# Relative-position products of two heads from one block-diagonal operand, spread over other rounds, and another order of DMAs, in an eight-core macaron block

## The chip, the cores and the metric

One Trainium2 chip; the program runs on 8 of its cores, each on half of one sequence (256 of 512 tokens), with no exchange between cores. The metric is device time in microseconds of the slowest core. Engines: PE (matrix products), ACT (scalar engine), DVE (vector engine), POOL (GpSimd), SP (it issues DMAs here). Each takes its own instructions in order and waits on semaphores.

## The reference, cut to what matters

```python
x = x + 0.5 * ffn(layernorm(x))      # 8 experts of 352 hidden, best 2 of a softmax gate, and a shared one of 192
x = x + attention(layernorm(x))      # 16 heads of 8
x = x + 0.5 * ffn(layernorm(x))
# attention: logits = q k^T / sqrt(8) + pos, all fp32
# pos[l, m] = q4[l] . rel[m - l], only for |m - l| < 100; elsewhere -1e8
q4 = q_pos.reshape(L, -1, H, HD)
logits = jnp.einsum('lbhd,hmd->lbhm', q4, used)          # rows by relative position
x = jnp.pad(logits, ...).reshape(bh, L + 1, 2 * L - 1)   # skew: row l shifted by l
```

The query rows of `pos` come, by the reference's reshapes, from other tokens than the sequence's own; the kernel loads those as two further tiles ("afar").

## The kernel before, in words

**Jobs.** A core runs three FFN jobs: job 0 for the afar tokens and 100 halo tokens (356 columns), job 1 for its own 256 tokens, job 2 for the same after attention. Jobs 0 and 1 are one list of rounds; a round i has up products of unit u (24 units of up to 128 hidden rows a job; six products of float32r operands split in high and low parts), tanh on ACT, two DVE instructions that make g ("hidden"), a multiplication by the expert's gate on POOL ("weigh"; for units of mixed experts ACT first copies some gate rows, "join"), and PE's "down" product five rounds later. A down needs its unit's weighing, the weighing that of POOL's queue before it.

**Order.** A Python list `STEPS` holds every step of the program; each engine walks it and takes the kinds it knows, in that order. `put` and `spread_out` insert other steps in rounds. Rounds 24 to 47 carry the ups of job 1; downs run to 23 of job 1 after them; then "drain" (ACT copies the job's sum), "back" (transposes), add, norm, and the projections of queries and keys.

**Relative products.** `relr` holds the embeddings, 32 rows for each of 4 heads in a group j (4 copies of 8 dims for the split), 200 columns. `q_afar` holds the queries likewise. A "piece" is two heads for 128 queries: PE multiplies (L1019), ACT copies the 2 x 199 columns into `rl` (L860), whose margins POOL has filled with -1e8 ("pad", L546, L547). Pieces 0 to 7 are query tile 0, pieces 8 to 15 tile 1; `rl` is shared, so pieces 8 to 11 wait until the first half of tile 0 has been written out. SP writes `rl` in halves to HBM (`rel_rows`, L489, 920 KB each) and reads it back along diagonals as `band`, eight DMAs a tile (L499). The score step (DVE, L719) adds `band` to the dot product of queries and keys and takes the row maximum; "low" subtracts it (DVE L727, POOL L560).

**Heads.** 32 steps (2 tiles x 16 heads) of dot, score, low, turn, exp, pv in groups of four. "warm" steps are transposes of the identity (L905) that PE runs in gaps.

Banks 5, 6 and 7 of PSUM serve projections, pieces, transposes in turn (`misc_bank`); a step waits for what held its bank.

Of the kernel before, what the change touches and what calls it, by code (L numbers as in the profile page):

```python
# [12 lines left out]
P = 128  # L13
# [92 lines left out]

SMALL_AT = [0, E, E + 6, E + 6 + NJ, E + 6 + 2 * NJ, E + 6 + 2 * NJ + E * E]
WIDE_AT = [0, NJ * P, 2 * NJ * P] + [2 * NJ * P + i * D for i in range(1, 5)]
# [106 lines left out]


def spread_out(steps, rounds, start, end):

    for i in range(start, end):
        rounds[i] += steps[len(steps) * (i - start) // (end - start):len(steps) * (i + 1 - start) // (end - start)]  # L220


def all_steps():
# [7 lines left out]
    def put(*at):  # L231
        for i, kind in at:
# [13 lines left out]
    afar = combining([("proj", "afar", j) for j in range(NJ)])  # L246
    afar = afar[:-3] + [("piece", 0), ("piece", 1)] + afar[-3:] + [("piece", m) for m in range(2, PAIRS)]
    spread_out(afar, rounds, end + 8, 2 * NU - 2)
    spread_out(combining([("proj", "halo", j) for j in range(NJ)] + [("v", 0)]),
               rounds, 2 * NU - 4, 2 * NU + DOWN_LAG - 2)  # L250
    steps += sum(rounds, [])

    late = [("piece", m) for m in range(PAIRS, 2 * PAIRS)]
    steps += [("drain", 1), ("warm", 2, DOT_BANK), ("back", 1), ("warm", 2, DOT_BANK)] + late[:2] + [("add", 1, t) for t in JOBS[1]] + late[2:4]
    steps += [("stat", 3, t) for t in JOBS[1]] + [("variance", 3)] + late[4:6] + [("rsqrt", 3), ("warm", 4, DOT_BANK)] + late[6:]
    steps += [("scale", 3), ("warm", 2, DOT_BANK), ("turned", 1), ("warm", 4, DOT_BANK)]
# [60 lines left out]
def build_program(nc):  # L317
# [12 lines left out]
    with ExitStack() as ctx:  # L330
# [16 lines left out]

        small = sb("small", [P, SMALL_AT[-1]])
        gate, part, bq, bk, tri = (small[:, c0:c1] for c0, c1 in zip(SMALL_AT, SMALL_AT[1:]))
        tri = tri.rearrange("p (a b) -> p a b", a=E)  # L350
# [3 lines left out]
        bks = sb("bks", [P, NJ]); bq_lo = sb("bq_lo", [P, NJ]); bk_lo = sb("bk_lo", [P, NJ])  # L354
        relr = sb("relr", [P, NJ, RW], F32R)
        ident = sb("ident", [P, P]); mhalf = sb("mhalf", [P, NT])
# [24 lines left out]
        rl = sb("rl", [P, H, QP])  # L381
        rel, rel_rest = (rl[:].rearrange("p h r -> p (h r)")[:, i * NJ * RW:(i + 1) * NJ * RW] for i in range(2))
        sc = [sb("sc0", [P, SC_RING[0], KEY_TILES[0] * P]),
# [70 lines left out]
        def piece_move(m):  # L454
            qt, pair = divmod(m, PAIRS)
            heads = rl[:].rearrange("p (a b g) r -> p a g b r", b=2, g=4)
            return (heads[:, pair // 4, pair % 4, :, QL:QL + NREL],
                    bank[:, misc_bank("piece", m), 0:2 * RW].rearrange("p (t r) -> p t r", t=2)[:, :, 0:NREL])
# [10 lines left out]
        def _(sp):  # L469
# [14 lines left out]
            sp.wait_ge(s_pad, 2)  # L484
            for qt in range(QT):
                for a in range(2):
                    sp.wait_ge(s_rl, qt * PAIRS + 4 * a + 4)
                    dst = bass.AP(scratch.tensor, scratch.offset + qt * QS + 8 * a * QP, [[ROW + 1, P], [1, 8 * QP]])
                    sp.dma_start(dst, rl[:, 8 * a:8 * a + 8, :].rearrange("p h r -> p (h r)")).then_inc(s_rw[qt][a], 16)  # L489
# [16 lines left out]
        def _(pool):  # L506
            nc.gpsimd.memset(mhalf[:], -0.5).then_inc(s_half, 1)

            def fill(qt):
                k0, count = KEYS[qt]  # L510
                for c0, c1 in ((0, k0), (k0 + count, KEY_TILES[qt] * P)):
                    if c0 < c1:
                        nc.gpsimd.memset(sc[qt][:, :, c0:c1], NEG).then_inc(s_fill, 1)

# [42 lines left out]
            def low(n):  # L557
                pool.wait_ge(s_sc, n + 1)
                at = scored(n)
                nc.gpsimd.tensor_tensor(at, at, smax[:, n % SMAX_RING:n % SMAX_RING + 1].broadcast_to(at.shape),  # L560
                                        ALU.subtract).then_inc(s_low[1], 1)

# [23 lines left out]
        def _(dve):  # L586
# [136 lines left out]
            def low(n):  # L723
                if n % 2 == 0:
                    dve.wait_ge(s_sc, n + 1)
                    at = scored(n)
                    nc.vector.tensor_scalar(at, at, smax[:, n % SMAX_RING:n % SMAX_RING + 1], None, ALU.subtract).then_inc(s_low[0], 1)  # L727

# [19 lines left out]
            def relr_steps(i):  # L748
# [18 lines left out]
        def _(act):  # L767
# [19 lines left out]
            def relr_steps(i):  # L787
                if i == 0:
                    act.wait_ge(s_rel, 16)
                    nc.scalar.copy(relr[:].rearrange("p j r -> p (j r)"), rel).then_inc(s_relr, 1)  # L790
                if i == 1:
# [70 lines left out]
            def exp(n):  # L862
# [3 lines left out]
                act.wait_ge(s_t, n + 1)  # L866
                nc.scalar.activation(pT[:, n % PT_RING, 0:w], bank[:, TURN_BANK + n % 2, 0:w], ACT.Exp).then_inc(s_pT, 1)  # L867

# [19 lines left out]
        def _(pe):  # L888
# [13 lines left out]

            def warm(count, b):
                for _ in range(count):
# [106 lines left out]
            def piece(i):  # L1011
                b = free_bank("piece", i)
                qt, pair = divmod(i, PAIRS)
                j, row = 2 * (pair // 4), pair % 4
                r = slice(32 * row, 32 * row + 32)
                pe.wait_ge(s_relr, 3)
                pe.wait_ge(s_qk, PROJS.index(("proj", "afar", j + 1)) + 1)
                for a in range(2):
# [138 lines left out]
```

## Time and profile before

| | us |
|---|---|
| median of 3 runs (200.09 to 202.99) | 200.63 |
| the profiled execution | 199.32 |
| its span, slowest core (core 1) | 197.5 |
| the eight cores' spans | 193.7 to 197.5 |
| PE busy | 170.1 (86%) |
| DVE busy | 116.6 (59%) |
| ACT busy | 94.1 (48%) |
| POOL busy | 87.1 (44%) |

Times in rows are us from the start of the span, on core 1. In a timeline row the first number is the start, the second how long (from the first start to the last end where several are merged, xN), then engine, line, operation, `out<-in` tiles and shapes, and in brackets the idle time of that engine ahead and who ended it. SPq is SP's queue, where only the issue is shown. In rows of the chain of waits stand start, length and what held the chain. `g`, `th`, `weight`, `rl`, `band` are the tiles named above; `weight` holds gates in the jobs and scores of the second tile in attention. PE's ends are modelled, so neighbours overlap.

### The profile page before, as it was taken

Reading aid. Unit: us, or ns where it says so; the run is one execution under the profiler, and the core shown is the slowest. Engines: PE = TensorE matmul, PEld = TensorE weight load, DVE = VectorE, ACT = ScalarE, POOL = GpSimd, SP = SyncE. Lnnn points to the kernel's source line nnn. Section 1 sums busy time; section 2 is a strip of 40 time slices with the busy share of each in tenths; the row PEclk is TensorE's granted clock in tenths of the full one; section 3 lists DMA queues with packets and bytes.
Section 4 is the critical chain, followed back from the end, with each engine's and each line's share of the span. In section 5 each row is a group of like instructions: output and inputs, shape, how many; then the busy total and the mean of one; then the engine's idle time right before and its main releaser. Section 6 shows DMA issues by size and latency. Waiting matters only on the chain.

```text
span 197.5 us, 3375 instructions; the slowest of 8 cores (193.7 to 197.5 us)
## 1 busy us (share of the span) xinstructions
PE 170.1 (86%) x1070; PEld 136.9 (69%) x1070; DVE 116.6 (59%) x348; ACT 94.1 (48%) x235; POOL 87.1 (44%) x117
## 2 busy tenths in 40 slices
PE   0397999999999998999799699809996989999993
PEld 0295988788887987888576456406674668899981
DVE  1427887868986687664542684017543137866760
ACT  2246376555653455778467743302543314554440
POOL 3283389565899464544130063006312010666560
PEclk9999999999999999999997975555597999999999
DMA  4999800000000000005599959950000000000000
GB/s 96 224 312 320 300 24 0 3 0 0 2 3 0 0 3 0 0 2 237 180 134 130 324 106 123 123 53 2 3 0 0 5 0 0 3 0 0 0 5 28
DMA packets 9362, 13.56 MB, mean 69 GB/s; under 512 B 1152, under 2 KB 7808, under 8 KB 9344
## 3 DMA queue, kind: packets, MB, share of 16 engines
q1 hardware_dynamic: 9056, 13.23, 30.2%
q8 instruction: 9, 0.15, 0.4%
q10 hardware_dynamic: 288, 0.11, 0.2%
q14 instruction: 9, 0.07, 0.1%
HBM read 9.44 MB, written 3.90 MB: 68 GB/s over the span
## 4 chain that ended last, share of the span: by engine, by line
PE 60%; DMA 16%; DVE 8%; SPq 5%; ACT 4%; issue 4%; POOL 1%; DVEq 0%; ACTq 0%; POOLq 0%
PE bank L977 16%; PE bank L940 9%; PE bank L941 9%; PE bank L944 8%; DMA band<-rel_rows 7%; DMA rel_rows<-rl 6%; DMA band<-w_in 4%; PE bank L1053 4%; PE bank L959 3%; PE bank L1075 2%; SPq L499 2%; PE bank L1019 2%; DVE xn L612 2%; PE bank L1001 1%; DVE hs L669 1%
## 5 line engine op out<-in xcount | busy, mean ns | idle before, releaser
L539 POOL TENSOR_TENSOR g<-g,weight 128x256 f32<-128x256 f32 (+1 forms) x66 | 52.9, 821 | 45.1 <-ACT weight L823 22.2
L940 PE MATMUL bank<-xhi,w_hi 128*128 128x256 f32 (+1 forms) x144 | 57.9, 402 | 2.9 <-DVE g L683 1.0
L801 ACT ACTIVATE th<-bank 128x256 f32<-128x256 f32 (+1 forms) x72 | 29.6, 412 | 40.3 <-PE bank L944 35.4
L977 PE MATMUL bank<-g,w 128*128 128x256 f32 (+1 forms) x144 | 46.9, 413 | 1.0 <-POOL g L539 0.9
L669 DVE SCALAR_TENSOR_TENSOR hs<-th,bank 128x256 f32<-128x256 f32 (+1 forms) x72 | 32.5, 452 | 20.5 <-ACT th L801 20.3
L941 PE MATMUL bank<-xhi,w_lo 128*128 128x256 f32 (+1 forms) x144 | 44.5, 309 | 0.0
L944 PE MATMUL bank<-xlo,w_hi 128*128 128x256 f32 (+1 forms) x144 | 44.4, 308 | 0.0
L940 PEld LDWEIGHTS bank<-xhi,w_hi 128*128 128x128 f32 x144 | 28.4, 197 | 8.8 <-DVE g L683 2.5
L683 DVE TENSOR_TENSOR g<-hs,bank 128x256 f32<-128x256 f32 (+1 forms) x66 | 30.1, 456 | 6.5
L941 PEld LDWEIGHTS bank<-xhi,w_lo 128*128 128x128 f32 x144 | 28.7, 199 | 3.4 <-issue 0.2
L944 PEld LDWEIGHTS bank<-xlo,w_hi 128*128 128x128 f32 x144 | 28.4, 197 | 0.1
L867 ACT ACTIVATE g<-bank 128x256 f32<-128x256 f32 (+1 forms) x32 | 13.4, 438 | 24.7 <-PE bank L1053 23.8
L977 PEld LDWEIGHTS bank<-g,w 128*128 128x128 f32 x144 | 22.4, 189 | 3.0 <-POOL g L539 1.9
L719 DVE CUSTOM_DVE_ANT_0 weight<-bank,band 128x328 f32<-128x328 f32 x16 | 7.4, 496 | 15.7 <-DMA band<-rel_rows 9.8
L560 POOL TENSOR_TENSOR weight<-weight,smax 128x328 f32<-128x328 f32 x8 | 6.5, 814 | 19.3 <-DVE smax L719 19.3
L526 POOL TENSOR_TENSOR rstd<-ve,mhalf 128x3 f32<-128x3 f32 (+2 forms) x6 | 4.2, 705 | 20.3 <-DVE ve L603 20.3
L1040 PE MATMUL bank<-k,q 32*128 32x228 f32 (+1 forms) x32 | 6.5, 518 | 7.0 <-DVE smax L719 6.9
L560 POOL TENSOR_TENSOR sc<-sc,smax 128x228 f32<-128x228 f32 x8 | 4.8, 594 | 16.0 <-DVE smax L719 16.0
L1075 PE MATMUL bank<-g,v 128*32 128x128 f32 (+1 forms) x160 | 11.2, 358 | 0.2 <-ACT g L867 0.2
L917 PE MATMUL bank<-ident,xn 128*128 128x128 f32 x7 | 2.0, 372 | 10.4 <-DVE xn L612 10.4
L775 ACT CAST w_hi<-band 128x384 fp32r<-128x384 f32 (+3 forms) x16 | 7.8, 508 | 6.5 <-DMA band<-w_in 6.3
L1040 PEld LDWEIGHTS bank<-k,q 32*128 32x128 f32 x32 | 3.4, 245 | 10.1 <-issue 7.2
(96 smaller groups left out, 237.6 us busy)
## 6 DMA issues: line engine op xcount, KB each, us to landing
rel_rows<-rl SPq DMA_DIRECT2D x4, 920.0 KB, 7.7
band<-rel_rows SPq DMA_DIRECT2D x9, 215.0 KB, 9.5
band<-w_in SPq DMA_DIRECT2D x10, 192.0 KB, 6.7
w<-w_in SPq DMA_DIRECT2D x2, 384.0 KB, 8.3
wide<-wide_in SPq DMA_DIRECT2D x1, 768.0 KB, 12.0
band<-w_in SPq DMA_DIRECT2D x2, 256.0 KB, 8.0
w<-w_in SPq DMA_DIRECT2D x1, 512.0 KB, 9.7
band<-w_in SPq DMA_DIRECT2D x2, 224.0 KB, 9.0
```

The costliest lines, as they stand in the source:

```text
L539: nc.gpsimd.tensor_tensor(gc[0:m, at, 0:w], g[0:m, n % G_RING, 0:w], weight[0:m, UNITS[u][0][0], 0:w], ALU.mult).then_inc(s_gc, 1)
L560: nc.gpsimd.tensor_tensor(at, at, smax[:, n % SMAX_RING:n % SMAX_RING + 1].broadcast_to(at.shape), ALU.subtract).then_inc(s_low[1], 1)
L669: nc.vector.scalar_tensor_tensor(hs[0:m, n % 2, 0:w], th[0:m, n % TH_RING, 0:w], 1.0, bank[0:m, b1, c1:c1 + w], ALU.add, ALU.mult).then_in ...
L683: nc.vector.tensor_tensor(to, hs[0:m, n % 2, 0:w], h3, ALU.mult).then_inc(s_g, 1)
L801: nc.scalar.activation(th[0:m, n % TH_RING, 0:w], bank[0:m, b1, c1:c1 + w], ACT.Tanh, scale=0.5).then_inc(s_th, 1)
L867: nc.scalar.activation(pT[:, n % PT_RING, 0:w], bank[:, TURN_BANK + n % 2, 0:w], ACT.Exp).then_inc(s_pT, 1)
L940: mm(out, hi_w[:, cols], hi_x, start=True, stop=False)
L941: mm(out, lo_w[:, cols], hi_x, start=False, stop=False)
L944: ins = mm(out, hi_w[:, cols], lo_x, start=False, stop=True)
L977: mm(bank[:, Y_BANK, 0:w], w2[0:m, u, :], hidden, start=(u == 0), stop=(u == NU - 1)).then_inc(s_y, 1)
L1040: mm(bank[:, DOT_BANK + row, 0:count], q[r, j, qt * P:(qt + 1) * P], k[r, j, k0:k0 + count], start=True, stop=True).then_inc(s_s, 1)
L1075: ins = mm(bank[VW * row:VW * (row + 1), O_BANK[part], j * P:(j + 1) * P], v[0:m, kt, n % H, :], pT[0:m, n % PT_RING, kt * P:(kt + 1) * P] ...
```

## The change

Each piece becomes one product over all 128 rows of a group: `relr` gets four variants a group, in each of which the rows of three heads are zero, and two neighbouring variants (400 columns) are the moving operand. ACT's first and second step and DVE's third now make the split embeddings in spare space of `rl`; four DVE steps (rounds 22 to 25) multiply them by a row mask, and the pad waits for all seven. A piece needs one group's projection, not two. Ten pieces stand in job 1's rounds and two between its last downs, four after the drain (before: eight and eight). Halo projections 0 and 1 leave the rounds; warm transposes stand between the last downs. The norm of job 0's result, its transposes and first projection come one round earlier. Joins of the later units come one round earlier. SP issues write (1,0) before the reads of tile 0 and write (1,1) before those of tile 1. Scores are kept negated, so that "low" is a multiply and add with the maximum (POOL: tensor_scalar) and exp takes scale -1.

```diff
-        for ahead in (3, 0):
+        for ahead in (4, 3, 0):
...
-                if ahead and len(UNITS[down_u]) > 1:
+                if ahead == (4 if down_u > NU // 2 else 3) and len(UNITS[down_u]) > 1:
                     steps.append(("join", down_j, down_u))
...
+FIRST_PIECES, LATE_PIECES = 10, 12
...
-        (16, ("relr", 0)), (18, ("relr", 1)), (20, ("relr", 2)), (26, ("pad",)))
+        (16, ("relr", 0)), (18, ("relr", 1)), (20, ("relr", 2)), *[(22 + i, ("relr", 3 + i)) for i in range(4)], (26, ("pad",)))
...
-        *[(end + 2, ("stat", 2, t)) for t in NORMS[2]], (end + 3, ("variance", 2)), (end + 5, ("rsqrt", 2)),
-        (end + 6, ("scale", 2)), (end + 7, ("turned", 0)))
+        *[(end + 2, ("stat", 2, t)) for t in NORMS[2]], (end + 2, ("variance", 2)), (end + 4, ("rsqrt", 2)),
+        (end + 4, ("scale", 2)), (end + 6, ("turned", 0)))
...
+    afar = combining([("proj", "afar", j) for j in range(NJ)]) + [("piece", m) for m in range(FIRST_PIECES)]
+    spread_out(afar, rounds, end + 7, 2 * NU)
+    spread_out(combining([("proj", "halo", j) for j in range(NJ)] + [("v", 0)]), rounds, 2 * NU - 1, 2 * NU + DOWN_LAG - 1)
+    spread_out([("piece", m) for m in range(FIRST_PIECES, LATE_PIECES)], rounds, 2 * NU + 1, 2 * NU + DOWN_LAG)
+    for i in range(2 * NU, 2 * NU + DOWN_LAG):
+        rounds[i].append(("warm", 2, DOT_BANK, 2 * NU - 3))
...
+            write(0, 0)
+            write(0, 1)
+            write(1, 0)
+            read(0)
+            write(1, 1)
+            read(1)
...
-                pool.wait_ge(s_relr, 3)
+                pool.wait_ge(s_relr, 7)
                 nc.gpsimd.memset(rl[:, :, 0:QL], NEG).then_inc(s_pad, 1)
...
+                if i > 2:
+                    row = i - 3
+                    dve.wait_ge(s_relr, 3)
+                    nc.vector.tensor_scalar(relr[:, :, row, :], rel_split.rearrange("p (j r) -> p j r", j=NJ), rows_of[:, row:row + 1],
+                                            None, ALU.mult).then_inc(s_relr, 1)
...
-                j, row = 2 * (pair // 4), pair % 4
-                r = slice(32 * row, 32 * row + 32)
-                pe.wait_ge(s_relr, 3)
-                pe.wait_ge(s_qk, PROJS.index(("proj", "afar", j + 1)) + 1)
-                for a in range(2):
-                    ins = mm(bank[:, b, a * RW:(a + 1) * RW], q_afar[r, j + a, qt * P:(qt + 1) * P], relr[r, j + a, :], start=True,
-                             stop=True)
-                ins.then_inc(s_r, 1)
+                j, row = pair // 2, 2 * (pair % 2)
+                pe.wait_ge(s_relr, 7)
+                pe.wait_ge(s_qk, PROJS.index(("proj", "afar", j)) + 1)
+                mm(bank[:, b, 0:2 * RW], q_afar[:, j, qt * P:(qt + 1) * P], relr[:, j, row:row + 2, :], start=True,
+                   stop=True).then_inc(s_r, 1)
```

DVE around the end of job 0, from the hidden step of its unit 21 on; of before:

```order
L669 SCALAR_TENSOR_TENSOR hs<-th,bank 128x356
L683 TENSOR_TENSOR g<-hs,bank 128x356
L669 SCALAR_TENSOR_TENSOR hs<-th,bank 64x356
L681 SCALAR_TENSOR_TENSOR g<-hs,bank 64x356
L669 SCALAR_TENSOR_TENSOR hs<-th,bank 128x256
L681 SCALAR_TENSOR_TENSOR g<-hs,bank 128x256
L669 SCALAR_TENSOR_TENSOR hs<-th,bank 128x256
L683 TENSOR_TENSOR g<-hs,bank 128x256
```

and of the change:

```order
L680 SCALAR_TENSOR_TENSOR hs<-th,bank 128x356
L694 TENSOR_TENSOR g<-hs,bank 128x356
L773 TENSOR_SCALAR relr<-rl,small 128x4x200
L680 SCALAR_TENSOR_TENSOR hs<-th,bank 64x356
L692 SCALAR_TENSOR_TENSOR g<-hs,bank 64x356
L773 TENSOR_SCALAR relr<-rl,small 128x4x200
L680 SCALAR_TENSOR_TENSOR hs<-th,bank 128x256
L692 SCALAR_TENSOR_TENSOR g<-hs,bank 128x256
L773 TENSOR_SCALAR relr<-rl,small 128x4x200
L680 SCALAR_TENSOR_TENSOR hs<-th,bank 128x256
L694 TENSOR_TENSOR g<-hs,bank 128x256
L773 TENSOR_SCALAR relr<-rl,small 128x4x200
```

One masking step follows each of four hidden steps: of units 22 and 23 of job 0, and 0 and 1 of job 1.

POOL in the same place, the same in both but for line numbers; of the change (unit 20's and 21's weighing, the two pads, a clear of `band`, unit 22's weighing):

```order
L551 TENSOR_TENSOR g<-g,weight 128x356 x2
L558 MEMSET rl 128x16x16
L559 MEMSET rl 128x16x15
L567 MEMSET band 128x752
L551 TENSOR_TENSOR g<-g,weight 128x356
```

What moved is not the order but what the first MEMSET of `rl` waits for: the last of the four masking steps, in place of the third `relr` step.

ACT at the end of job 1, from the tanh of its last unit on; of the change (`weight<-weight` is the join of unit 22, `rl<-bank` piece copies, `hi` and `lo` a projection's two halves):

```order
L817 ACTIVATE th<-bank 64x256
L839 COPY weight<-weight 32x256
L876 COPY rl<-bank 128x2x199 x2
L865 ACTIVATE hi<-bank,bks 128x100
L867 ACTIVATE lo<-bank,bk_lo,small 128x100
...
L876 COPY rl<-bank 128x2x199 x2
L843 COPY yT<-bank 128x256
```

The pair hi and lo stands there four times. Before, two of the four halo pairs and no piece copy stood between that tanh and the drain (`yT`), and the join stood behind the first of those pairs.

## Rows read from the trace of the kernel before

**Rows 1.** The page: shares of the chain that ended last.
```profile
PE 60%; DMA 16%; DVE 8%; SPq 5%; ACT 4%; issue 4%; POOL 1%; DVEq 0%; ACTq 0%; POOLq 0%
```

**Rows 2.** The chain of waits in order of time: start, length, what.
```profile
103.64 11.47 DMA rel_rows<-rl
```

**Rows 3.** Timeline: first scores of the two tiles, last products between.
```profile
112.88 0.39 DVE L719 CUSTOM_DVE_ANT_0 sc<-bank,band 128x228 f32<-128x228 f32 x1
...
127.15 0.66 PE L1075 MATMUL bank<-g,v 100*32 100x128 f32 x8
132.49 0.50 DVE L719 CUSTOM_DVE_ANT_0 weight<-bank,band 128x328 f32<-128x328 f32 x1 [9.81 <-DMA band<-rel_rows]
```

**Rows 4.** Timeline of SP's queue: issues of row writes and band reads.
```profile
88.62 4.31 SPq L489 DMA_DIRECT2D rel_rows<-rl  x2
96.28 5.08 SPq L499 DMA_DIRECT2D band<-rel_rows  x8
101.53 2.43 SPq L489 DMA_DIRECT2D rel_rows<-rl  x2
115.19 5.00 SPq L499 DMA_DIRECT2D band<-rel_rows  x8
```

**Rows 5.** Stretches: length, busy of PE to POOL, clock, DMA share, GB/s.
```profile
89.00:89.50 0.50, 0.50 (x6) 0.40 (x6) 0.42 (x2) 0.12 (x1) 0.23 (x1) 1.00 0.35 147
97.50:98.00 0.50, 0.50 (x3) 0.24 (x2) 0.00 (x0) 0.00 (x0) 0.00 (x0) 1.00 0.26 54
```

**Rows 6.** The chain of waits: rounds of job 1, down and piece.
```profile
85.58 0.43 PE bank L977 x2
86.72 0.43 PE bank L977 x2
...
88.46 0.43 PE bank L977 x2
...
93.56 0.43 PE bank L977 x2
```

**Rows 7.** Timeline: POOL's root, PE's down behind it, transposes of normed rows.
```profile
71.60 0.85 POOL L526 TENSOR_TENSOR rstd<-ve,mhalf 128x3 f32<-128x3 f32 x1 [1.94 <-DVE ve L603]
73.20 0.70 PE L977 MATMUL bank<-g,w 128*128 128x256 f32 x2
76.13 0.52 PE L993 MATMUL bank<-ident,xn 128*128 128x128 f32 x3 [0.88 <-DVE xn L612]
```

**Rows 8.** Timeline of ACT: piece copies, a halo pair, the join.
```profile
89.38 0.89 ACT L860 COPY rl<-bank 128x398 f32<-128x398 f32 x2 [0.44 <-PE bank L1019]
94.81 0.35 ACT L849 ACTIVATE hi<-bank,bks 128x100 fp32r<-128x100 f32 x1 [0.77 <-DVE k L698]
95.51 0.40 ACT L823 COPY weight<-weight 32x256 f32<-32x256 f32 x1
```

**Rows 9.** Timeline (last row: chain of waits): DVE, POOL and PE at job 0's end.
```profile
54.34 1.05 DVE L758 SCALAR_TENSOR_TENSOR relr<-relr,small,rl 128x800 fp32r<-128x800 f32 x1
...
58.62 0.31 POOL L546 MEMSET rl<- 128x256 f32 x1
...
59.80 0.94 POOL L539 TENSOR_TENSOR g<-g,weight 128x356 f32<-128x356 f32 x1
60.21 0.42 DVE L669 SCALAR_TENSOR_TENSOR hs<-th,bank 128x256 f32<-128x256 f32 x1 [0.58 <-ACT th L801]
...
62.30 0.60 PE bank L977 x2
```

**Rows 10.** Line 727: DVE's one-source form by shape, min/median/max ns.
```profile
L727 DVE TENSOR_SCALAR sc<-sc,smax x8: 332/336/338, 113.5 to 122.4; 128x228 f32<-128x228 f32 x8
L727 DVE TENSOR_SCALAR weight<-weight,smax x8: 386/388/389, 133.3 to 148.0; 128x328 f32<-128x328 f32 x8
```

**Rows 11.** Stretches as in rows 5: pauses of PE and the clock behind.
```profile
102.50:106.00 3.50, 3.50 (x17) 3.02 (x14) 0.02 (x1) 1.84 (x5) 0.00 (x0) 0.53 1.16 122
...
148.50:150.50 2.00, 0.07 (x2) 0.03 (x1) 1.01 (x5) 0.15 (x1) 0.98 (x2) 1.00 0.00 0
150.50:153.50 3.00, 2.99 (x21) 2.24 (x22) 0.29 (x1) 1.42 (x4) 0.00 (x0) 0.50 0.00 0
```

More of the change, by code:

```diff
@@ L105 @@
 VW = 32
-SMALL_AT = [0, E, E + 6, E + 6 + NJ, E + 6 + 2 * NJ, E + 6 + 2 * NJ + E * E]
+SMALL_WIDTHS = (E, 6, NJ, NJ, E * E, 4)
+SMALL_AT = [sum(SMALL_WIDTHS[:i]) for i in range(len(SMALL_WIDTHS) + 1)]
 WIDE_AT = [0, NJ * P, 2 * NJ * P] + [2 * NJ * P + i * D for i in range(1, 5)]
@@ L242, in all_steps @@
     put((end - 1, ("drain", 0)), (end, ("back", 0)), *[(end + 1, ("add", 0, t)) for t in JOBS[0]],
-        *[(end + 2, ("stat", 2, t)) for t in NORMS[2]], (end + 3, ("variance", 2)), (end + 5, ("rsqrt", 2)),
-        (end + 6, ("scale", 2)), (end + 7, ("turned", 0)))
[L246 to L250, printed above, removed]
+        *[(end + 2, ("stat", 2, t)) for t in NORMS[2]], (end + 2, ("variance", 2)), (end + 4, ("rsqrt", 2)),
[6 more added lines that the diff above has]
+        rounds[i].append(("warm", 2, DOT_BANK, 2 * NU - 3))
     steps += sum(rounds, [])
-    late = [("piece", m) for m in range(PAIRS, 2 * PAIRS)]
-    steps += [("drain", 1), ("warm", 2, DOT_BANK), ("back", 1), ("warm", 2, DOT_BANK)] + late[:2] + [("add", 1, t) for t in JOBS[1]] + late[2:4]
-    steps += [("stat", 3, t) for t in JOBS[1]] + [("variance", 3)] + late[4:6] + [("rsqrt", 3), ("warm", 4, DOT_BANK)] + late[6:]
+    late = [("piece", m) for m in range(LATE_PIECES, 2 * PAIRS)]
+    steps += [("drain", 1), ("warm", 2, DOT_BANK), ("back", 1), ("warm", 3, DOT_BANK)] + late[:2] + [("add", 1, t) for t in JOBS[1]]
+    steps += [("stat", 3, t) for t in JOBS[1]] + [("variance", 3), ("warm", 3, DOT_BANK)] + late[2:] + [("rsqrt", 3), ("warm", 6, DOT_BANK)]
     steps += [("scale", 3), ("warm", 2, DOT_BANK), ("turned", 1), ("warm", 4, DOT_BANK)]
@@ L348, in build_program @@
         small = sb("small", [P, SMALL_AT[-1]])
-        gate, part, bq, bk, tri = (small[:, c0:c1] for c0, c1 in zip(SMALL_AT, SMALL_AT[1:]))
+        gate, part, bq, bk, tri, rows_of = (small[:, c0:c1] for c0, c1 in zip(SMALL_AT, SMALL_AT[1:]))
         tri = tri.rearrange("p (a b) -> p a b", a=E)
@@ L381, in build_program @@
         rl = sb("rl", [P, H, QP])
-        rel, rel_rest = (rl[:].rearrange("p h r -> p (h r)")[:, i * NJ * RW:(i + 1) * NJ * RW] for i in range(2))
+        rel, rel_rest, rel_high, rel_split = (rl[:].rearrange("p h r -> p (h r)")[:, i * NJ * RW:(i + 1) * NJ * RW] for i in range(4))
         sc = [sb("sc0", [P, SC_RING[0], KEY_TILES[0] * P]),
@@ L454, in piece_move @@
         def piece_move(m):
-            qt, pair = divmod(m, PAIRS)
-            heads = rl[:].rearrange("p (a b g) r -> p a g b r", b=2, g=4)
-            return (heads[:, pair // 4, pair % 4, :, QL:QL + NREL],
+            pair = m % PAIRS
+            return (rl[:, 2 * pair:2 * pair + 2, QL:QL + NREL],
                     bank[:, misc_bank("piece", m), 0:2 * RW].rearrange("p (t r) -> p t r", t=2)[:, :, 0:NREL])
@@ L484, in _, with write, read @@
             sp.wait_ge(s_pad, 2)
-            for qt in range(QT):
-                for a in range(2):
-                    sp.wait_ge(s_rl, qt * PAIRS + 4 * a + 4)
-                    dst = bass.AP(scratch.tensor, scratch.offset + qt * QS + 8 * a * QP, [[ROW + 1, P], [1, 8 * QP]])
-                    sp.dma_start(dst, rl[:, 8 * a:8 * a + 8, :].rearrange("p h r -> p (h r)")).then_inc(s_rw[qt][a], 16)
+            def write(qt, a):
+                sp.wait_ge(s_rl, qt * PAIRS + 4 * a + 4)
+                dst = bass.AP(scratch.tensor, scratch.offset + qt * QS + 8 * a * QP, [[ROW + 1, P], [1, 8 * QP]])
+                sp.dma_start(dst, rl[:, 8 * a:8 * a + 8, :].rearrange("p h r -> p (h r)")).then_inc(s_rw[qt][a], 16)
+            def read(qt):
                 sp.wait_ge(s_neg, len(CLEAR_AT))
@@ L512, in fill @@
                     if c0 < c1:
-                        nc.gpsimd.memset(sc[qt][:, :, c0:c1], NEG).then_inc(s_fill, 1)
+                        nc.gpsimd.memset(sc[qt][:, :, c0:c1], -NEG).then_inc(s_fill, 1)
             fill(0)
@@ L559, in low @@
                 at = scored(n)
-                nc.gpsimd.tensor_tensor(at, at, smax[:, n % SMAX_RING:n % SMAX_RING + 1].broadcast_to(at.shape),
-                                        ALU.subtract).then_inc(s_low[1], 1)
+                nc.gpsimd.tensor_scalar(at, at, -1.0, smax[:, n % SMAX_RING:n % SMAX_RING + 1], ALU.mult, ALU.add).then_inc(s_low[1], 1)
             pool.wait_ge(s_half, 1)
@@ L726, in low @@
                     at = scored(n)
-                    nc.vector.tensor_scalar(at, at, smax[:, n % SMAX_RING:n % SMAX_RING + 1], None, ALU.subtract).then_inc(s_low[0], 1)
+                    nc.vector.tensor_scalar(at, at, -1.0, smax[:, n % SMAX_RING:n % SMAX_RING + 1], ALU.mult,
+                                            ALU.add).then_inc(s_low[0], 1)
             def onorm(qt, j0, j1):
@@ L789, in relr_steps @@
                     act.wait_ge(s_rel, 16)
-                    nc.scalar.copy(relr[:].rearrange("p j r -> p (j r)"), rel).then_inc(s_relr, 1)
+                    nc.scalar.copy(rel_high.bitcast(F32R), rel).then_inc(s_relr, 1)
                 if i == 1:
@@ L866, in exp @@
                 act.wait_ge(s_t, n + 1)
-                nc.scalar.activation(pT[:, n % PT_RING, 0:w], bank[:, TURN_BANK + n % 2, 0:w], ACT.Exp).then_inc(s_pT, 1)
+                nc.scalar.activation(pT[:, n % PT_RING, 0:w], bank[:, TURN_BANK + n % 2, 0:w], ACT.Exp, scale=-1.0).then_inc(s_pT, 1)
             def keep(qt, j0, j1):
@@ L901, in free_bank, with warm @@
                 return b
-            def warm(count, b):
+            def warm(count, b, hidden_done=0):
+                if hidden_done:
+                    pe.wait_ge(s_g, hidden_done)
                 for _ in range(count):
```

11 lines of the change are left out of this document (5 added, 6 removed).

## The prediction

> **What bounds the kernel now.** I read the page's shares of the chain first, then the chain of waits in order of time, then the timelines of the engines where the chain leaves them. The chain is 60% PE and 16% DMA [rows 1]: the FFN jobs are PE's, and one DMA stretch is everybody's. In order of time that stretch opens with a write of band rows that takes 11.47 us from issue to landing [rows 2]. DVE says the same from its side: the first score of the first query tile starts at 112.88 us, that of the second at 132.49 after 9.81 us idle, released by the DMA into `band`; PE has ended the first tile's products at 127.8 and has nothing to do [rows 3]. So the end of the kernel is the arrival of band 1 plus 65 us of work, and an edit ahead of it counts only by what it does to that arrival.
>
> SP's queue shows what the arrival is made of [rows 4]. Write (0,1) is issued at about 92.6 and landed by 96.28, when the eight reads of band 0 begin to be issued. Writes (1,0) and (1,1) follow at 101.53 and 103.64; the last is landed at 115.19, though a write alone takes 3.7 us (92.6 to 96.28): the queue serves in order of issue. Band 1 is read from 115.19 and usable at 132.49. The arrival is 96.28 + 18.9 + 17.3.
>
> **The change, part by part.**
>
> *Writes and reads.* Write (1,0) is now issued ahead of the reads of band 0. The same bytes go through the same queue; but its chain starts when the copy of piece 11 is done (call it T1), no longer when write (0,1) has landed. One thing is won: a write's first bytes move 0.7 us after the issue (88.62 to about 89.3), a read's 1.4 us (96.28 to about 97.7) [rows 4, 5], and the reads' start is now hidden behind the write. Arrival = T1 + 18.2 + 17.3, and break-even is T1 = 97.0.
>
> *T1, with the end of job 0 left where it was.*
> (a) A round of job 1 with nothing beside it takes 1.14 us, one with a pair of pieces 1.74 [rows 6]: 0.60 a pair, 2.4 for four. The new piece is one product of 400 columns on all rows, which the trace does not have. Its bounds: six up products of 256 columns take the round less the down's 0.43, 0.71 or 0.12 each, so 0.18 for 400; and a down's two passes over 256 columns, 0.43 [rows 6]. I take 0.18, the row of the same operand type. Eight stand in the rounds: 1.45, so 0.9 saved. Halo projections 0 and 1 leave these rounds, 0.25 each by their columns: 0.5 saved.
> (b) PE waits for the normed rows of job 0 (until 76.13, about 1 us) and, until 73.20, 0.36 us for a weighing that stands on POOL behind the reciprocal root [rows 7]. The transposes move one round back, the root moves ahead of weighing 5. The root waits for the variance (its 71.60 less the hidden step that now follows it, 0.9) and takes 0.85: weighing 5 ends near 72.3, about 0.9 after PE comes to its down, where PE lost 1.4 in the two waits. The first projection moves up with the transposes into the slack. 0.6 saved.
> The last up ended at 93.56 [rows 6]: now 91.55.
> (c) Behind it ACT has the longer list: tanh and join at 0.4, four copies at 0.45, four halo pairs at 0.70 (94.81 to 95.51) [rows 8], 5.4 us. PE's own, six downs at 0.43, ten warm transposes, halos and pieces, is 5.3 and runs beside it.
> (d) Piece 11 stands behind the last down on PE, and its copy ends the list: 0.3. T1 = 97.25, arrival 132.75: **+0.3 us**. The bounds are 95.5 and 99.5 (pieces at 0.43).
> Band 0 lands at T1 + 0.7 + 2.4 + 12.1 + 1 (a write's 2.4 and the reads' 12.1 out of [rows 4]), 113.5; the first tile then takes its 15 us and still ends before band 1. So the later first score costs nothing while band 1 bounds.
>
> *The block-diagonal operand and POOL.* DVE gets four tensor_scalar of 800 columns in rounds 22 to 25, and the two pad memsets on POOL now wait for the last. Behind the pad in POOL's queue stand a clear and the weighing of job 0's unit 22, and PE's down of unit 22 waits for that. DVE was free 0.58 us before 60.21 and then did unit 1 of job 1 [rows 9]; back to back that unit would end at 59.6 + 0.87 = 60.5, so the fourth new instruction ends at 60.5 + 4x. The nearest rows for x are the one-source tensor_scalar at 228 and 328 columns, 336 and 388 ns [rows 10]: 0.52 ns a column, 0.63 at 800, 0.6 with the start of one under the end of the other. The other bound is the two-source form at 800 columns, 1.05 [rows 9]. I take 0.6: 62.9. Then pads and clear 1.18 (58.62 to 59.80) and the weighing 0.9 [rows 9]: 65.0. PE was at that down at 62.30 [rows 9]. **Stall 2.7 us**; 4.5 with x = 1.05, 2.2 with x = 0.47. PE's queue is in order, job 1 is PE's, and T1 moves with it.
>
> The skill speaks for the low bound: the Trainium skill, VectorE: DVE Perf Modes, section on the tier table, gives an SBUF-to-SBUF tensor_scalar in fp32 the double rate; the rows at 228 and 328 columns agree. The two-source form stays at single rate there, as 1.05 us at 800 columns shows.
>
> *PE's clock.* From 148.5 to 150.5 PE is nearly idle, and from 150.5 to 153.5 the granted clock is 0.50, the lower of its levels; from 102.5 to 106, behind thin work, it is 0.53 [rows 11]. After the 1 us pause at 75 it stays full. A pause of 2.7 us where PE bounds should be answered in the same way: 3 to 3.5 us at half speed cost 1.5 to 1.75. Between 0 and 1.75 I take **1.2 us**. The Trainium skill, TensorE: Matmul & The Clock Gate, section on oscillation, has PE restart cold after waiting for an operand; by that the term would be its upper end.
>
> *At nothing.* The added warm transposes behind the drain hide under the root and the scaling; if the clock no longer falls at 102.5, projections come sooner and the first tile waits for band 0 all the same. Joins one round ahead let POOL start earlier where PE does not wait for it; the one at the end of job 1 is inside (c). Negated scores keep the number of instructions, and POOL's step works beside DVE's and PE's dots. Behind the arrival nothing changes.
>
> **Sum:** 0.3 + 2.7 + 1.2 = +4.2 us. The profiled execution took 199.32, which gives 203.5; it lay 1.3 below the median of 200.63, which gives 204.8. Forecast 204.2.
>
> **The rivals.**
> 1. *No clock drop*, since full-rate work surrounds the pause: +3.0, 203.0. Chance 0.14.
> 2. *Dearer new instructions*: x = 1.05 adds 1.8, or pieces at 0.43 add 2: 206.0 to 206.2. For it: the output type is new for this instruction. Chance 0.16.
> 3. *The wait is covered*, POOL being late at the pad anyway; only the chain of the bands is left: +0.3, 200.5. Against it: POOL has its weighings done at 58.6, 4 us before. Chance 0.18.
> 4. *The other side, faster.* ACT's copies keep up with PE and piece 11 is early. T1 95.5 makes the arrival 131.0: 199.1 without the POOL wait. It decides where T1, the wait included, is under 97.0; a gain of 2% also needs reads that move faster without writes behind them. Against it: ACT's list of 5.4 us. Chance 0.12.
>
> **Numbers.** Forecast 0.40, rivals as above. About 2% (4.0 us: 196.6 and 204.6) is what a measurement can tell from no change. The forecast's own spread is 202.5 to 205.7 (x and the clock), half of it above 204.6: with rival 2, slower is 0.36. Faster than 196.6 is 0.06 of rival 4, and 0.58 lies within. The range 199.6 to 206.1 leaves out part of 4 and the top of 2.
>
> **What the changed profile would show.** On POOL the pad memsets after some 4 us idle, released by DVE; on PE a pause of near 3 us before the down of job 0's unit 22, released by POOL, and some 3 us of granted clock at 0.5 behind it. On SP three writes, the third near 101 us, the reads of band 0 right behind. On DVE a wait for the band before the first tile's first score and again 6 to 9 us before the second's. The forecast is wrong if the pads start by 60 us, if write (1,0) is issued before 97, or if the second tile's first score does not wait for DMA.

## The result, and the profile after

| | before | after |
|---|---|---|
| median of 4 runs, us | 201.4 (200.09 to 202.99) | 209.39 (208.57 to 209.62) |
| the profiled execution | 199.32 | 209.49 |
| its cores' spans | 193.7 to 197.5 | 197.8 to 207.7 |

The ratio is 1.042 [1.037, 1.046]: slower by 8.0 us between these medians and by 8.4 by the ratio, where 204.2 and at most 206.1 were forecast. The direction and the chain of waits were right; the price was half of the true one, and the term for PE's clock is the step that failed. In the experiments below, executions in which one die ran slower than the other at a lower clock, or that took over 1.5% longer than the fastest, are left out of times and ratios.

The new profile's chain gives DMA the same share as in [rows 1] and more to the waits of the issuing side and to POOL:

```profile
PE 54%; DMA 16%; DVE 9%; SPq 8%; issue 6%; POOL 3%; ACT 3%; DVEq 0%; ACTq 0%; POOLq 0%
```

The answer to [rows 9] is the timeline of core 2, the slowest. Columns are as in the timelines ahead of the prediction.

```profile
58.64 0.63 DVE L773 TENSOR_SCALAR relr<-rl,small 128x800 fp32r<-128x800 f32 x1
...
60.24 0.62 DVE L773 TENSOR_SCALAR relr<-rl,small 128x800 fp32r<-128x800 f32 x1
...
63.04 0.63 DVE L773 TENSOR_SCALAR relr<-rl,small 128x800 fp32r<-128x800 f32 x1
...
63.73 0.31 POOL L558 MEMSET rl<- 128x256 f32 x1 [4.95 <-DVE relr L773]
...
64.91 0.94 POOL L551 TENSOR_TENSOR g<-g,weight 128x356 f32<-128x356 f32 x1
...
65.91 0.96 PE L995 MATMUL bank<-g,w 128*128 128x356 f32 x1 [2.56 <-POOL g L551]
...
80.64 0.70 PE L995 MATMUL bank<-g,w 128*128 128x256 f32 x2 [0.42 <-POOL g L551]
82.89 0.52 PE L1011 MATMUL bank<-ident,xn 128*128 128x128 f32 x3 [0.18 <-ACT weight L831]
```

This is the forecast chain: each masking instruction takes 0.63 us, POOL is idle for 4.95 us until the last of them has ended, then come the pad and the weighing, and PE pauses for 2.56 us ahead of the down product of unit 22. It is so on all eight cores (2.55 to 2.57).

What comes behind the pause isn't the same on all eight. These are 2 us stretches of core 2: length, busy time of PE, PEld, DVE, ACT and POOL with their counts, then the granted clock.

```profile
62.00:64.00 2.00, 1.35 (x9) 0.93 (x7) 1.89 (x5) 0.77 (x2) 0.27 (x2) 1.00 0.00 0
64.00:66.00 2.00, 0.10 (x1) 0.10 (x1) 1.17 (x3) 0.00 (x0) 2.00 (x5) 0.89 0.00 0
66.00:68.00 2.00, 2.00 (x6) 1.49 (x7) 0.00 (x0) 0.00 (x0) 2.00 (x4) 0.50 0.00 0
...
72.00:74.00 2.00, 2.00 (x10) 1.78 (x9) 0.84 (x2) 0.28 (x1) 0.00 (x0) 0.50 0.00 0
74.00:76.00 2.00, 2.00 (x10) 1.82 (x10) 0.81 (x3) 0.39 (x1) 0.00 (x0) 0.55 0.00 0
76.00:78.00 2.00, 2.00 (x16) 1.89 (x15) 1.65 (x8) 1.17 (x3) 0.00 (x0) 1.00 0.00 0
```

And the same of core 1:

```profile
62.00:64.00 2.00, 0.39 (x4) 0.18 (x2) 1.80 (x5) 0.38 (x1) 1.21 (x4) 1.00 0.00 0
64.00:66.00 2.00, 1.04 (x5) 0.83 (x6) 0.42 (x1) 0.00 (x0) 2.00 (x4) 1.00 0.00 0
66.00:68.00 2.00, 2.00 (x13) 1.37 (x12) 0.84 (x2) 0.84 (x2) 2.00 (x4) 1.00 0.00 0
```

Core 2 runs at 1.2 GHz from 66 to nearly 76 us with a PE that has work all the time; core 1 stays at 2.4 GHz. Cores 0, 2, 4, 6 and 7 fell, cores 1, 3 and 5 didn't; before the change no core fell between 56 and 86 us. The cost can be read, as PE does the same work on every core from that down product to the first transpose of job 0's normed rows: 12.70 us on each of cores 1, 3 and 5; 15.56, 16.98, 15.71, 15.60 and 16.88 on cores 0, 2, 4, 6 and 7. So a fall costs **2.9 to 4.3 us**, and the metric takes the core that has most of it.

The end still hangs on band 1. On core 1, to be held against [rows 3, 4]:

```profile
90.89 10.88 SPq L492 DMA_DIRECT2D rel_rows<-rl  x3
101.89 5.99 SPq L504 DMA_DIRECT2D band<-rel_rows  x8
107.92 0.58 SPq L492 DMA_DIRECT2D rel_rows<-rl  x1
118.11 0.40 DVE L730 CUSTOM_DVE_ANT_0 sc<-bank,band 128x228 f32<-128x228 f32 x1 [3.03 <-DMA band<-rel_rows]
120.16 5.00 SPq L504 DMA_DIRECT2D band<-rel_rows  x8
137.69 0.50 DVE L730 CUSTOM_DVE_ANT_0 weight<-bank,band 128x328 f32<-128x328 f32 x1 [8.94 <-DMA band<-rel_rows]
```

Three writes stand ahead of the first reads, the first tile's score waits for its band too, and the second tile's starts 5.2 us later than before on this core and at 142.13 on core 2. Before, the eight cores had it between 130.64 and 132.49.

### The profile page after: what moved, and what is told of

Its sections match the earlier page's. It is cut to its first block, busy times and chain, and to the rows that moved or that the text cites. A ratio compares the mean times of both kernels' runs of the same rounds, so it can differ in the third digit from the quotient of the medians.

```text
span 207.7 us, 3379 instructions; the slowest of 8 cores (197.8 to 207.7 us)
## 1 busy us (share of the span) xinstructions
PE 173.0 (83%) x1070; PEld 140.5 (68%) x1070; DVE 119.4 (57%) x352; ACT 93.7 (45%) x235; POOL 84.5 (41%) x117
## 4 chain that ended last, share of the span: by engine, by line
PE 54%; DMA 16%; DVE 9%; SPq 8%; issue 6%; POOL 3%; ACT 3%; DVEq 0%; ACTq 0%; POOLq 0%
PE bank L995 15%; PE bank L958 8%; PE bank L959 7%; PE bank L962 7%; DMA band<-rel_rows 6%; DMA rel_rows<-rl 6%; SPq L504 5%; DMA band<-w_in 4%; PE bank L1068 4%; PE bank L1090 2%; PE bank L977 2%; POOL g L551 2%; DVE g L694 2%; DVE hs L680 2%; PE bank L1019 1%
## 5 line engine op out<-in xcount | busy, mean ns | idle before, releaser
L995 PE MATMUL bank<-g,w 128*128 128x256 f32 (+1 forms) x144 | 49.4, 430 | 3.1 <-POOL g L551 3.0
L959 PE MATMUL bank<-xhi,w_lo 128*128 128x256 f32 (+1 forms) x144 | 45.6, 317 | 0.0
L962 PE MATMUL bank<-xlo,w_hi 128*128 128x256 f32 (+1 forms) x144 | 45.5, 316 | 0.0
L958 PEld LDWEIGHTS bank<-xhi,w_hi 128*128 128x128 f32 x144 | 29.5, 205 | 10.5 <-DVE g L694 3.4
L959 PEld LDWEIGHTS bank<-xhi,w_lo 128*128 128x128 f32 x144 | 29.7, 206 | 3.2 <-issue 0.4
L962 PEld LDWEIGHTS bank<-xlo,w_hi 128*128 128x128 f32 x144 | 29.5, 205 | 0.1
L995 PEld LDWEIGHTS bank<-g,w 128*128 128x128 f32 x144 | 23.3, 197 | 4.9 <-POOL g L551 3.9
L1055 PE MATMUL bank<-k,q 32*128 32x228 f32 (+1 forms) x32 | 6.5, 490 | 11.6 <-DVE smax L730 11.5
L572 POOL TENSOR_SCALAR weight<-weight,smax 128x328 f32<-128x328 f32 x8 | 4.9, 614 | 20.3 <-DVE smax L730 20.3
L572 POOL TENSOR_SCALAR sc<-sc,smax 128x228 f32<-128x228 f32 x8 | 3.8, 476 | 19.1 <-DVE smax L730 19.1
L977 PE MATMUL bank<-ident,spread 128*128 128x128 f32 x56 | 10.6, 284 | 0.0
## 6 DMA issues: line engine op xcount, KB each, us to landing
wide<-wide_in SPq DMA_DIRECT2D x1, 768.0 KB, 12.2
```

The costliest lines, as they stand in the source:

```text
L958: mm(out, hi_w[:, cols], hi_x, start=True, stop=False)
L959: mm(out, lo_w[:, cols], hi_x, start=False, stop=False)
L962: ins = mm(out, hi_w[:, cols], lo_x, start=False, stop=True)
L977: ins = nc.tensor.transpose(bank[:, b, i * P:(i + 1) * P], comb[:, i, e:e + 1].broadcast_to([P, P]), ident[:])
L995: mm(bank[:, Y_BANK, 0:w], w2[0:m, u, :], hidden, start=(u == 0), stop=(u == NU - 1)).then_inc(s_y, 1)
L1055: mm(bank[:, DOT_BANK + row, 0:count], q[r, j, qt * P:(qt + 1) * P], k[r, j, k0:k0 + count], start=True, stop=True).then_inc(s_s, 1)
```

## Experiments

Ratios are to the kernel before on the same chip, with the 95% interval. The first 55 us of an execution differ by about 3 us between cores in every kernel here, so traces are compared from a common point of the program behind that.

### The pause taken away: a_pad, a_order, a_both

```diff
-... *[(22 + i, ("relr", 3 + i)) for i in range(4)], (26, ("pad",)))     # a_pad, a_both
+... *[(22 + i, ("relr", 3 + i)) for i in range(4)], (36, ("pad",)))
```
```diff
             write(0, 1)                                                 # a_order, a_both
-            write(1, 0)
             read(0)
+            write(1, 0)
             write(1, 1)
```

> The changed kernel with one edit: the clearing of the padded columns, which in the changed kernel waits on POOL for the last masking and holds back the weighing of unit 22, stands ten rounds later in POOL's list. Theory A (the pause of about 2.6 us that PE makes before the down product of unit 22, and the half clock that follows it on five of eight cores, are the loss): the weighing starts near 60, PE has no pause there, no core falls to half clock between 60 and 80, the first transposition of the second job's tail starts 3 us earlier on every core and 5 to 6 us earlier on the cores that had fallen; the second tile's first score near 134, time about 201 to 202. Theory B (the new order on SP is the loss, the pause is hidden behind the wait for the band): the time stays at 208 to 209.5, although the pause is gone.

> The changed kernel with SP's old order: the read of band 0 is issued before the first row write of the second tile. Theory A (pause and clock are the loss): read 0 is issued some 3 us earlier, as soon as the second row write of the first tile has landed and no longer when piece 11 is copied; the second row write moves through the same queues no earlier, so the second tile's first score starts 3 us earlier too, time about 206; cores 0, 2, 4, 6 and 7 still fall to half clock at 66 to 75. Theory B (the new order is the whole loss): time about 200 to 201. Theory C (the order costs nothing, since the writes and not the reads fill the queues): 209.

> The changed kernel with both edits, the clearing of the padded columns ten rounds later and SP's old order. If pause and order add up (theory A), the second tile's first score starts near 131 and the time is 199 to 200, that is level with the kernel before or up to 1% below it, since the saving of the shorter pieces in the rounds is then all that is left of the change. If only one of the two is the loss, the time equals that of the run which undoes this one. If something else in the change costs (theory D: dearer masked operands or wider copies), it stays above 202.

Measured: **a_pad 202.92, 1.006 [1.002, 1.010]**; a_order 209.71, 1.037 [1.026, 1.048]; **a_both 201.14, 1.0005 [0.995, 1.006]**. Theory A holds for a_pad and a_both, though each takes some 1 us more than it said.

Where the pad stands decides alone over 3.6 of the 4.2 points. In a_pad no core is at half clock between 24 and 100 us; core 1 in the stretches where the changed kernel paused:

```profile
62.00:64.00 2.00, 2.00 (x14) 1.64 (x13) 1.83 (x5) 0.43 (x2) 0.00 (x0) 1.00 0.00 0
64.00:66.00 2.00, 2.00 (x12) 1.40 (x12) 1.79 (x5) 1.14 (x3) 1.50 (x2) 1.00 0.00 0
```

The masking itself goes on in it at the same time and price, so the four instructions on DVE cost nothing that can be seen; what cost was the wait that another queue had for them. a_order takes what its theory C said and is not told from the changed kernel, its interval being 2 points wide. My 206 for it rested on 3 us that the old order would win; counted from the transposes of job 0's normed rows, as the mean of the eight cores, the second tile's first score comes only 1.2 us sooner. Nor were the cores that fell the same: here they were 0 to 3, 5 and 6, six of eight. a_pad against a_both sizes the order better: 0.6%, 1.1 us. Their traces agree. Counted from the transposes of job 0's normed rows, as means of eight cores, the reads of band 0 are issued at 24.2 us in a_pad and at 21.2 in a_both; from there to the second tile's first score it is 35.7 and 37.1. The new order starts the reads 3.0 us later, when piece 11 is copied, and wins back 1.4 behind that.

### The pause filled: a_warm

```diff
+    down = rounds[NU + 3].index(("down", 0, NU - 2))
+    rounds[NU + 3].insert(down, ("warm", 24, MISC_BANK + 1, NU))     # waits until DVE has made unit 23
```

> The changed kernel with 24 transpositions more on PE, whose results nobody uses, placed just ahead of the down product of unit 22, where PE makes its pause of about 2.6 us: they fill the pause and leave the wait for POOL as it is. If the half clock after the pause is what the prediction missed, no core falls below full clock at 66 to 75, the tail of the second job starts on all cores near 77.7, as on cores 1, 3 and 5 of the changed kernel, and the time is 204.5 to 205.5. If the half clock is hidden and the wait alone is the loss, the time stays at 209; if the added transpositions outlast the pause, it is up to 1 us more than these.

Measured: **204.19, 1.014 [1.005, 1.024]**. The time is 0.3 us below the expected range, and the ratio is 2.8 points below the changed kernel's. Core 2, timeline and stretches:

```profile
61.89 2.78 PE L925 MATMUL bank<-ident 128*128 128x128 f32 x24
...
64.63 0.87 PE L997 MATMUL bank<-g,w 128*128 128x356 f32 x2
```
```profile
64.00:66.00 2.00, 2.00 (x15) 1.57 (x12) 0.10 (x1) 0.00 (x0) 2.00 (x4) 1.00 0.00 0
66.00:68.00 2.00, 2.00 (x12) 1.35 (x11) 0.84 (x2) 0.84 (x3) 2.00 (x4) 1.00 0.00 0
```

The down product comes no sooner (64.44 to 65.94 on the eight cores, against 62.39 on core 1 of a_pad): the wait is still there. But no core falls, and from it to the transposes all eight take 12.70 to 12.72 us, the time of the cores that hadn't fallen. So the fall is a loss of its own, 2.8% or 5.5 us by the ratios, with an interval about 2 points wide, and not a shadow of the wait. By the traces it was 4.3 us on the slowest core.

### The same two in the kernel before: b_mask, b_maskwarm

```diff
+                if i > 2:                                            # DVE steps in rounds 22 to 25
...
+                    nc.vector.tensor_scalar(spare[:, :, i - 3, :], rel_rest..., part[:, 3:4], None, ALU.mult)
...
-                pool.wait_ge(s_relr, 3)                              # the pad
+                pool.wait_ge(s_relr, 7)
```

> The kernel before with the four masking operations of the changed kernel added on VectorE, into a buffer that nobody reads, and with POOL's clearing of the padded columns waiting for them; nothing else of the change. Theory A (pause and clock are most of the loss, whatever the pieces do): PE pauses 2 to 3 us ahead of the down product of unit 22, half or more of the cores fall to half clock for 7 to 10 us, time 206 to 209. Theory B (the changed kernel needs its pieces in the rounds for the loss, since they thin out PE's work): the pause alone costs at most 2 us, no core falls, time 201 to 203.5.

> The kernel before with the four masking operations and POOL's wait for them, as in b_mask, and 24 transpositions on PE in the pause ahead of the down product of unit 22, whose results nobody uses. b_mask was 3.2% slower than the kernel before. Theory A (of that, 2 to 2.5 us are the wait itself and the rest, some 4 us, is the half clock behind the pause): no core falls to half clock between 60 and 80, and the time is 1.0 to 1.6% above the kernel before, 202.5 to 204. Theory B (the wait is the whole of it): still 3.2% above. Theory C (the clock is the whole of it and the wait is made good later, in the slack ahead of the normed rows of job 0): within 0.5% of the kernel before.

Measured: **b_mask 207.56, 1.032 [1.026, 1.038]; b_maskwarm 204.07, 1.015 [1.004, 1.026]**. Nothing of the new pieces, orders or operands is in these kernels, and three quarters of the loss is there: theory A in both. (Both also take over the changed kernel's `dynamic_dma_scratch_size=4096`, which no run has alone.) In b_mask the pause is 2.5 us on all cores again. Cores 0, 1 and 4 don't fall and take 14.11 us from the down product to the transposes; the others take 15.64 to 17.22. Core 7:

```profile
63.93 1.55 PE L981 MATMUL bank<-g,w 128*128 128x356 f32 x2 [2.52 <-POOL g L539]
```
```profile
62.00:64.00 2.00, 0.07 (x1) 0.07 (x1) 1.20 (x4) 0.00 (x0) 2.00 (x5) 0.91 0.00 0
64.00:66.00 2.00, 2.00 (x6) 1.49 (x7) 0.00 (x0) 0.00 (x0) 2.00 (x4) 0.50 0.00 0
```

and core 1, with the same pause a little earlier:

```profile
62.44 0.87 PE L981 MATMUL bank<-g,w 128*128 128x356 f32 x2 [2.53 <-POOL g L539]
```
```profile
60.00:62.00 2.00, 0.00 (x0) 0.00 (x0) 1.72 (x5) 0.38 (x1) 1.73 (x4) 1.00 0.00 0
62.00:64.00 2.00, 1.56 (x9) 1.21 (x9) 0.00 (x0) 0.00 (x0) 2.00 (x4) 1.00 0.00 0
```

Equal pauses, opposite answers; what decides which core falls stays open. The falls of b_mask are shorter than those of the changed kernel: 3.4 us at 1.2 GHz on cores 5 and 6, which costs them 1.5 and 1.6 us against the three that didn't fall, and 6.8 us on cores 2, 3 and 7, which costs 3.0 to 3.1. With the filling, no core falls between 60 and 80, and the ratio is 1.7 points, or 3.4 us, below that of b_mask.

### The new order in the kernel before: b_order

The diff is that of SP's list, applied to the old kernel the other way round.

> The kernel before with one edit: SP's new order, the first row write of the second tile ahead of the read of band 0. Theory A (the order costs only what piece 11 is late for, a_pad against a_both having shown 0.6%): in the kernel before piece 11 is copied some 5 us after the second row write of the first tile has landed, so read 0 is issued near 101, the second tile's first score starts 3 to 5 us later, time 204 to 206. Theory B (the row write that is already through by then shortens the wait for band 1 by as much as read 0 is late): time 200.5 to 202.

Measured: **204.53, 1.018 [1.014, 1.023]**. Theory A holds. On core 1 the reads of band 0 are issued at 100.09 (96.28 before) and the second tile's first score starts at 136.27 (132.49). The old kernel copies piece 11 later: from job 0's last transposes ("back") to the first read it is 36.4 us in the mean of the cores, in a_pad 33.5. So the same order costs it more.

### The wait for the band itself: b_split, a_split, b_early, a_bsplit

All kernels so far leave the 9 us wait of [rows 3] alone. These cut each band read in two, eight heads each, and issue a half when its own row write has landed.

```diff
-                for written in s_rw[qt]:
-                    sp.wait_ge(written, 16)
+                sp.wait_ge(s_rw[qt][half], 16)
...
-                if h == 0:
-                    dve.wait_ge(s_sk[qt], 16 * (P // GROUP))
+                if h % 8 == 0:                                       # b_early: at h == 0, for both halves
+                    dve.wait_ge(s_sk[qt][h // 8], 16 * (P // GROUP))
...
+            write(0, 0); write(0, 1); read(0, 0); read(0, 1)         # a_split: write(1, 0) ahead of read(0, 0)
+            write(1, 0); write(1, 1); read(1, 0); read(1, 1)
```

> The kernel before with the two band reads cut in halves of eight heads each, every half with a semaphore of its own, and the scores waiting for a half and no longer for the whole; the order of the first writes and reads stays. Theory A (the end hangs on the arrival of the first data of band 1): the first eight heads' scores of the second tile start near 124 and those of heads 8 to 15 near 133, PE isn't idle from 128 to 132, and the time is 4 to 7 us shorter, 194 to 197.5. Theory B (what matters is the arrival of the last data, as the second eight heads wait for it as before): the first of these scores start early and the end moves by 2 us or less, 199 to 201. Theory C (16 more transfers on SP fill the queues): slower than 202.

> The changed kernel with the clearing of the padded columns ten rounds later, and with the same halved band reads; the order is the new one (first row write of the second tile ahead of band 0), and the first half of band 1 waits for that write alone. Theory A (the new order pays once band 1 is read in halves, since its first half no longer waits for the last row write): the first eight heads' scores of the second tile start near 125, the others near 134, time 194 to 197. Theory B (halves of band 0 and the last row write hold the first half of band 1 back): the first scores start at 128 or later, 198 to 201. Theory C (no gain from halves at all): 202 to 203, as without them.

> b_split with one thing taken back: the band reads are still cut in halves and each half is still issued when its own row write has landed, but the first score of a tile again waits for both halves. Theory A (the 5% come from the earlier issue of the first half, 4.3 us for band 0 and 5.7 us for band 1 on core 1): all of band 1 is there near 122.7, the first score of the second tile starts within 1 us of b_split's, and the time is 190 to 192. Theory B (they come from the scores that start on half a band): the first score of the second tile starts at 128 or later and the time is 196 to 200.

> The changed kernel with the clearing of the padded columns ten rounds later, SP's old order, and halved band reads as in b_split. Theory A (what is left of the change, the pieces and projections in the rounds, saves about as much as its tail costs): as b_split, 190 to 191.5. Theory B (with the band out of the way PE's work bounds, so that the shorter pieces now count): 188 to 189.5. Theory C (the longer tail ahead of the first attention products counts now): 192 to 193.

Measured: **b_split 190.28, 0.950 [0.944, 0.956]**; a_split 192.6, 0.960 [0.955, 0.965]; b_early 192.53, 0.959 [0.945, 0.974]; a_bsplit 190.47 and 191.9, 0.952 [0.936, 0.967]. b_split and a_split are faster than any of their theories had it, b_early is 0.5 us above the range of its theory A, and a_bsplit agrees with its own. b_split, core 1:

```profile
87.59 4.31 SPq L488 DMA_DIRECT2D rel_rows<-rl  x2
92.00 8.34 SPq L499 DMA_DIRECT2D band<-rel_rows  x16
100.49 2.72 SPq L488 DMA_DIRECT2D rel_rows<-rl  x2
109.45 8.09 SPq L499 DMA_DIRECT2D band<-rel_rows  x16
...
124.39 0.50 DVE L728 CUSTOM_DVE_ANT_0 weight<-bank,band 128x328 f32<-128x328 f32 x1 [2.02 <-PE bank L1049]
```

Against [rows 4] the first reads of band 0 are issued 4.3 us earlier, in the time in which the second row write is still on its way, and those of band 1 5.7 us earlier. The second tile's first score starts 8.1 us earlier and is released by PE, no longer by a DMA. (Of each of these, 1.0 us is core 1's own earlier start in this execution. Counted from the transposes of job 0's normed rows, as means of the eight cores, the three are 3.2, 5.9 and 8.8 us.) In b_early it starts at 123.73 with the same releaser, though it waits for all 16 reads; on four of the eight cores (up to 125.01) the DMA comes last. Counted in the same way it is 7.8 us earlier than before, and the reads of band 1 are issued 5.8 earlier. So most of the 5% goes with the earlier issue; scoring on half a band adds at most some 1%, within the intervals. A good part of the old wait was thereby not bytes, but reads that stood back until a write of other heads' rows had landed. What is left open is the other 2.0 us of b_early, by which the reads of band 1 are also shorter from issue to first score: no run has halved reads that are issued late, so the earlier issue isn't parted from the smaller transfers.

The saving is 10 us where the score comes 8.8 earlier. From that score to the end core 1 takes 63.9 us, and took 65.0 before; its granted clock stays at 0.50 until near 131.8 us, and stayed there until near 143.7 before and fell once more at 150.5 [rows 11]. Whether the clock is the reason isn't shown.

a_bsplit isn't told from b_split: with the pad out of the way and the wait for the band gone, what is left of the change shows no worth either way, within intervals of over 3 points.

## Why the prediction was wrong

**The step that failed: the term for PE's clock.** It was put at 1.2 us, with 1.75 as its bound. Measured: 2.9 to 4.3 us on each core that fell, 4.3 on the slowest. It was sized from a stretch of [rows 11] in which PE was at half clock for 3 us; here it was 6.8 us on cores 0, 4 and 6 and 10.2 on cores 2 and 7. (In b_mask two cores had 3.4 us and lost 1.5 and 1.6: the price of a microsecond at half clock was right, its length wasn't.) That row was taken behind a nearly idle stretch in attention, and nothing in it said that the length carries over; the bound came from one instance and was no bound. The Trainium skill, TensorE: Matmul & The Clock Gate, section on oscillation, reckons a fall's cost as the time at the low clock times one half. On core 2 the rows show some 10 us, which gives 5.1 against 4.3 measured. Of the difference 0.3 was slack: ahead of the down that waits for the weighing behind the root, core 2 idles 0.42 us (the row at 80.64 above) and core 1 0.72. Another 0.2 lies ahead of the work: the clock fell at 65.6, and the down product started at 65.91. The last 0.3 I can't place. My use of the same section, that it makes the term its upper end, went further than the section: the waits of its example are 3 to 5 us, the pause here is 2.6. The runs show that this was enough on some cores and not on others. And it carried over the same wrong length.

**A metric that takes the slowest core.** A cost that hits five of eight cores by unequal amounts counts at its largest. The eight spans of the changed kernel's profiled execution are 10 us apart, those before 4. In the prediction the fall was one number for all cores.

**POOL's wait: right.** 0.6 a masking instruction (0.63), a pause of 2.7 us (2.56), weighing over at 65.0 (64.9 on core 1, 65.85 on core 2). By ratios the wait alone costs 0.8% in the changed kernel (a_warm less a_pad) and 1.5% in the old one: 1.6 and 3.0 us around the 2.6 of the traces.

**T1, the order and the tail: too small by about 1 us.** Forecast +0.3, measured 0.6% in a_pad, 1.2 us. (By the traces, the second tile's first score comes 1.8 us later in a_pad than before, counted from job 0's last transposes, as means of eight cores.) Each new piece takes 0.18 as chosen. The last up ends 1.5 us earlier counted from job 0's last transposes ("back"; 26.5 instead of 28.0 on core 1 of a_both), where 2.0 were forecast. From its end to the end of piece 11's copy it is 6.5 us instead of 5.7, and that length is PE's, not ACT's, as the timeline of a_both shows on core 1, where the last up ends at 93.04:

```profile
97.34 0.49 ACT L876 COPY rl<-bank 128x398 f32<-128x398 f32 x1
97.90 0.70 PE L995 MATMUL bank<-g,w 64*128 64x256 f32 x2
98.53 0.45 PE L1035 MATMUL bank<-relr,q_afar 128*128 128x400 f32 x1
99.09 0.49 ACT L876 COPY rl<-bank 128x398 f32<-128x398 f32 x1 [1.26 <-PE bank L1035]
```

ACT waits 1.26 us for piece 11. PE needs 5.9 us up to there, where I had added its products to 5.3 and called them hidden. Arrival from T1 was forecast at 35.5; from the issue of the first read, which on core 1 of a_pad is 0.45 us behind the end of piece 11's copy (98.88 and 99.33), it is 35.7 in the mean of a_pad's cores.

**What was costed at nothing** stayed so: the masking on DVE (a_pad keeps it), the later first score (it waits 1.9 to 3.5 us for its band in the changed kernel and a_pad, without effect on the end), the added warm transposes. Seven of the eight cores fall to half clock behind 98 us in the kernel before, core 1 at 102.5 [rows 11]; in the changed kernel no core falls between 77 and 117, and the end doesn't show it, as the prediction had it. Joins, negated scores and the transposes were not run by themselves; a_both, which has them all, is level with the kernel before within 0.6%.

**The sum:** 2.6 (wait) + 4.3 (clock, slowest core), both by rows, + 1.2 (order and tail, by a_pad's ratio) = 8.1, against 8.0 between medians and 8.4 by the ratio. The rivals: no clock drop was wrong on five cores and right on three; dearer instructions were wrong; the covered wait and the faster outcome were wrong. None of them held 209, since none had a dearer clock than the forecast's bound.

## What to carry to other kernels

Before a step is put behind a new wait on an in-order queue, look at what else stands behind it: the pad's own result wasn't needed for ten more rounds, and moving it there gave back 3.6 points of the 4.2. Price a pause of PE at its length plus what a half clock of unknown length may cost on the worst core, or fill it with transposes that nobody reads. And where a transfer's arrival sets the end, ask first whether it waits for more than its own bytes: the two halves were worth more than the whole change cost.

## What the runs showed that was not expected

- A pause of 2.5 to 2.6 us brings the clock down on some cores and not on others of the same execution: five of eight in the changed kernel, six of eight in a_order, five of eight in b_mask, none where 24 transposes filled it. The length at 1.2 GHz behind it was 6.8 or 10.2 us in the changed kernel and also 3.4 in a_order and b_mask, with PE busy behind the pause.
- A write alone took 3.7 us from issue to landing, but the last write ahead of band 1, issued behind eight reads, took 11.5 on core 1 of the kernel before and 12.2 on core 1 of the changed one. With reads in halves the DMA engines' share is 0.90 or more in every stretch of 4 us from 92 to 124 on core 1 of b_split; before, it was 0.45 from 96 to 100.
- POOL's "low" takes 476 ns at 228 columns and 614 at 328 as a tensor_scalar, where the tensor_tensor of the kernel before took 594 and 814; no run has this alone, and a_both's time doesn't show it.
